# First-layer expert weights by DMA per slot in place of copies by VectorE

**Profile.** The page is one execution under the profiler, slowest core; times in us unless marked ns, Lnnn a source line. Parts: engine busy times, 40 slices in busy tenths (PEclk is TensorE's granted clock), DMA queues, the critical chain, the costliest instruction groups (busy, mean ns, idle before and its releaser), DMA issues.

```text
span 576.2 us, 13083 instructions
## 1 busy us (share of the span) xinstructions
PE 465.9 (81%) x3793; PEld 448.6 (78%) x3793; DVE 432.9 (75%) x1819; ACT 327.0 (57%) x902; POOL 358.7 (62%) x354
## 2 busy tenths in 40 slices
PE   2768999999998898988868889999998889888000
PEld 2668989999898888888757878999998888788000
DVE  4575796989898897877585785445479899889775
ACT  3133446453645436664445556677788888888433
POOL 2374645464544468777776377767777777377770
PEclk9797999999999989798987999999999999999555
DMA  7798887888789783666826245666856777586641
GB/s 197 251 315 265 285 257 268 267 279 262 274 260 307 219 301 131 233 201 199 240 98 207 79 143 161 179 180 168 228 157 182 219 212 210 158 225 174 176 127 42
DMA packets 127572, 120.04 MB, mean 208 GB/s; under 512 B 8432, under 2 KB 111120, under 8 KB 127376
## 3 DMA queue, kind: packets, MB, share of 16 engines
q1 hardware_dynamic: 117568, 101.73, 56.8%
q0 software_dynamic: 8192, 16.79, 10.3%
q10 hardware_dynamic: 1744, 0.69, 0.7%
HBM read 69.37 MB, written 41.94 MB: 193 GB/s over the span
## 4 chain that ended last, share of the span: by engine, by line
PE 34%; DVE 28%; issue 12%; DMA 10%; ACT 9%; POOL 4%; SPq 1%; DVEq 1%; POOLq 0%; ACTq 0%
PE AG L712 11%; DMA adj_st<-in_adj 7%; PE AG L538 6%; PE AG L731 6%; POOL gath L480 4%; DVE vv L1112 4%; DVE st L1055 3%; PE TR L697 3%; PE GP L731 2%; ACT xn L797 2%; DVE sm L1103 2%; PE TR L731 2%; DVE mm_ L1128 2%; ACT hid L980 2%; DVE ysb L1407 2%
## 5 line engine op out<-in xcount | busy, mean ns | idle before, releaser
L470 POOL DMA_INDIRECT expert_inputs<-xhat,pos x128 | 125.8, 983 | 53.1 <-issue 38.6
L480 POOL DMA_INDIRECT gath<-expert_outputs,pos x128 | 126.0, 984 | 49.3 <-issue 47.3
L712 PE MATMUL AG<-w2b,hid 128*128 x768 | 122.5, 283 | 10.8 <-DVE ysb L1407 7.3
L712 PEld LDWEIGHTS AG<-w2b,hid 128*128 128x128 f32 x768 | 102.3, 194 | 15.6 <-issue 15.0
L538 PE MATMUL AG<-zp,mask_even 128*128 128x258 f32 (+1 forms) x512 | 80.7, 302 | 10.1 <-DVE vv L1112 6.1
L980 ACT ACTIVATE hid<-AG,wc 128x128 f32<-128x128 f32 x224 | 70.2, 369 | 30.8 <-PE AG L731 30.7
L1407 DVE TENSOR_TENSOR ysb<-AG,w2b 128x128 f32<-128x128 f32 x192 | 54.6, 284 | 42.1 <-PE AG L712 40.9
L538 PE MATMUL AG<-zp,mask_odd 128*128 128x258 f32 (+1 forms) x512 | 80.5, 302 | 5.9 <-DVE vv L1112 3.7
L731 PE MATMUL AG<-xsT,wc 128*128 128x128 f32 x448 | 71.4, 283 | 15.2 <-ACT hid L980 9.9
L835 ACT ACTIVATE ee<-vv,neg 128x256 f32<-128x256 f32 x64 | 32.6, 509 | 81.0 <-DVE vv L1112 80.1
L538 PEld LDWEIGHTS AG<-zp,mask_even 128*128 128x128 f32 x512 | 68.5, 199 | 12.3 <-issue 11.0
(11 more groups left out here) (153 smaller groups left out, 945.9 us busy)
## 6 DMA issues: line engine op xcount, KB each, us to landing
adj_st<-in_adj SPq DMA_DIRECT2D x32, 1024.0 KB, 7.2
expert_inputs<-zero SPq DMA_DIRECT2D x48, 256.0 KB, 8.0
xs<-expert_inputs SPq DMA_DIRECT2D x48, 256.0 KB
expert_outputs<-ysb SPq DMA_DIRECT2D x48, 256.0 KB
xhat<-in_x SPq DMA_DIRECT2D x8, 512.0 KB, 8.2
residual<-x1b SPq DMA_DIRECT2D x8, 512.0 KB, 4.5
xhat<-xn SPq DMA_DIRECT2D x8, 512.0 KB
out<-h SPq DMA_DIRECT2D x16, 256.0 KB, 4.0
```

What stands on the lines that cost most here:

```text
L470: pool.indirect_dma_start(xs_d[g][:, :], bass.IndirectOffsetOnAxis(ap=pos[:, b, k, t:t + 1], axis=0), xhat2[:, b * T + t, :], None).then_i ...
L480: pool.indirect_dma_start(gath[c % 4][:, t * KSEL + k, :], None, y_d[g][:, :], bass.IndirectOffsetOnAxis(ap=pos[:, n // T, k, n % T:n % T ...
L712: m = nc.tensor.matmul(YB[r % 2][:, 0:H], hid[:, r % 4, half, :], w2b2[:, bass.ds(e, 1), half * H:(half + 1) * H] .rearrange("p o c -> p ( ...
```

**Timings so far.**

- time, median of 3 runs: 580.97 us (577.82 to 582.04)
- profiled execution: 577.94 us, span 576.2 us
- PE busy: 465.9 us (81%)
- VectorE (DVE) busy: 432.9 us (75%)
- ScalarE (ACT) busy: 327.0 us (57%)
- GpSimd (POOL) busy: 358.7 us (62%)
- DMA: 120.04 MB, mean 208 GB/s

**Task.**

```python
def conv(x, w_rel, w_root, b):
    out = jnp.einsum('bnd,de->bne', x, w_root) + b
    for r in range(2):
        agg = jnp.einsum('bij,bid->bjd', masks[r], x) / deg[r]
        out = out + jnp.einsum('bjd,de->bje', agg, w_rel[r])
    return out

gate_logits = x @ gate_w + gate_b
topk_vals, topk_idx = jax.lax.top_k(gate_logits, 2)
topk_w = jax.nn.softmax(topk_vals, axis=-1)
h = jax.nn.relu(jnp.einsum('bsh,ehf->bsef', x, w1) + b1)      # 16 experts, 128 -> 256
expert_out = jnp.einsum('bsef,efh->bseh', h, w2) + b2         # 256 -> 128
sel = jnp.take_along_axis(expert_out, topk_idx[..., None], axis=2)
y = x + jnp.sum(topk_w[..., None] * sel, axis=2)
return (y - mean(y)) / jnp.sqrt(var(y) + 1e-5) * gamma + beta

x = x + gnn(layernorm(x), ..., adj, adj)
x = x + ffn(layernorm(x), ...)
```

**Modification.** The table `w1b1` and VectorE's copies are gone. `wc` has 16 places, and SyncE fills one from DRAM for each slot, 128 x 256 f32 at the address of the slot's expert, twelve slots ahead, once TensorE has finished the slot that used the place before. SyncE and ScalarE load the expert numbers from `emap` into registers, sixteen at a time; ScalarE reads the first bias from `b1c` at an address from a register. SyncE's loads and stores of tokens, results and residuals keep their sizes, and are issued between the weight loads of a walk over the slots.

```diff
--- before.py
+++ after.py
@@ -40,8 +40,8 @@
     LEAD = 4
     C0 = O0[1] + LEAD
     CT = O0[NG] - C0
-    B1C, B2C = F, FH * H
-    WCOLS = F + FH
+    B2C = FH * H
+    NWC = 2 * OCT
     PW = N // PAIRS
     AGW = 2 * H + 2
 
@@ -148,15 +148,13 @@
 
         with ExitStack() as graph_phase:
 
-            graph_phase.enter_context(nc.sbuf_tensor("below_adj_st", [P, E * WCOLS - 2 * T * PW], f32))
             adj_st = graph_phase.enter_context(nc.sbuf_tensor("adj_st", [P, 2, T, PW], i32))
             mask = [graph_phase.enter_context(nc.sbuf_tensor("mask_even", [P, T, T, P], f32r)), None]
             mask[1] = graph_phase.enter_context(nc.sbuf_tensor("mask_odd", [P, T, T, P], f32r))
 
 
-        w1b1 = sb("w1b1", [P, E, WCOLS])
+        wc = sb("wc", [P, NWC, F])
         w2b2 = sb("w2b2", [P, E, FH * H + H])
-        wc = sb("wc", [P, OCT, WCOLS])
         hid = sb("hid", [P, 4, FH, P])
         ysb = sb("ysb", [P, 2, QT, H])
         stc = sb("stc", [P, QT, 6])
@@ -179,7 +177,8 @@
 
 
         conv_w_in, w_in = sem("conv_w_in"), sem("w_in")
-        w1_in, w2_in, b2_in = sem("w1_in"), sem("w2_in"), sem("b2_in")
+        wc_in = [sem(f"wc_in{n}") for n in range(NWC)]
+        w2_in, b2_in = sem("w2_in"), sem("b2_in")
         x_in = sem("x_in")
         xb_in = sem("xb_in")
         adj_in = [sem(f"adj_in{u}") for u in range(2)]
@@ -193,7 +192,7 @@
         dve_const = sem("dve_const")
         dve_self = sem("dve_self")
         pe_b1, pe_bias = sem("pe_b1"), sem("pe_bias")
-        act_b1, act_b1c = sem("act_b1"), sem("act_b1c")
+        act_b1 = sem("act_b1")
         pe_xT, pe_hT, pe_yT = sem("pe_xT"), sem("pe_hT"), sem("pe_yT")
         act_xT, act_hT, act_yT = sem("act_xT"), sem("act_hT"), sem("act_yT")
         pe_z, act_zhi, dve_zlo = sem("pe_z"), sem("act_zhi"), sem("dve_zlo")
@@ -215,7 +214,7 @@
         dve_tiles = sem("dve_tiles")
         dve_gd, act_gp = sem("dve_gd"), sem("act_gp")
         pe_xsT, act_xsT = sem("pe_xsT"), sem("act_xsT")
-        dve_wc, pe_up, act_h = sem("dve_wc"), sem("pe_up"), sem("act_h")
+        pe_up, act_h = sem("pe_up"), sem("act_h")
         pe_y, dve_y = sem("pe_y"), sem("dve_y")
         dve_out = sem("dve_out")
         passed, passed_pool = sem("passed"), sem("passed_pool")
@@ -260,7 +259,7 @@
         block = ctx.enter_context(nc.Block())
 
         LAG = 2
-        AHEAD = 3
+        WLEAD = 12
         N_CONV, N_SMALL = 6, 5
         FIRST = 2
         N_DCONST = 11
@@ -304,6 +303,18 @@
                 if c < 2:
                     sp.wait_ge(x1_kept, 16 * NB)
                 sp.dma_start(uc[c % 2], x1_d[:, c * QT:(c + 1) * QT, :]).then_inc(x1_in[c % 2], 16)
+
+            def experts_of(s, n):
+
+                return nc.values_load_multi_w_load_instructions(
+                    emap[0:1, bass.ds(EPAD + s, n)], engines=(mybir.EngineType.SP,), min_val=0, max_val=E - 1,
+                    skip_runtime_bounds_check_because="place_tiles() clamps them to 0..E-1")[1]
+
+            def w1_load(s, e):
+
+                wait(sp, pe_up, s - NWC + 1)
+                sp.dma_start(wc[:, s % NWC, :], w1_d[bass.ds(e, 1), :, :].rearrange("e h f -> (e h) f"))\
+                    .then_inc(wc_in[s % NWC], 16)
 
             def clear(pieces):
 
@@ -348,7 +359,10 @@
             keep_x1(NB - 3)
             sp.wait_ge(dve_mask, NB * PAIRS)
             sp.wait_ge(act_mask, PAIRS)
-            sp.dma_start(w1b1[:, :, 0:F], w1_d.rearrange("e h f -> h e f")).then_inc(w1_in, 16)
+            sp.wait_ge(dve_tiles, 1)
+            of_next = list(experts_of(0, WLEAD))
+            for q in range(WLEAD):
+                w1_load(q, of_next[q])
             keep(NB - 3)
             sp.wait_ge(pe_ag, pair_no(1, NB - 1, PAIRS))
             w2_v = w2_d.rearrange("e (c p) h -> c p e h", p=P)
@@ -374,20 +388,32 @@
                 dst = out_v[:, bass.ds(c * QT, QT), :]
                 sp.dma_start(dst, oc[:, u, :, :]).then_inc(o_out[u], 16)
 
-            def oct_io(o, g, u=None, following=None):
-
-
-
-                g3, g4 = following or (g, g)
-                if g3 < NG:
-                    xs_load(2 * o + 3, g3, 1)
-                y_store(2 * o, g, 0)
-                if g4 < NG:
-                    xs_load(2 * o + 4, g4, 0)
-                if u is not None:
-                    out_store(o - C0 - 2, u)
-                    x1_load(o - C0)
-                y_store(2 * o + 1, g, 1)
+            def oct_io(o):
+
+                g = max(g for g in range(NG) if O0[g] <= o)
+                if o % 2 == 0:
+                    of_next[:] = experts_of(o * OCT + WLEAD, min(2 * OCT, (O0[NG] - o) * OCT - WLEAD))
+                for r in range(OCT):
+                    s = o * OCT + r
+                    if s + WLEAD < O0[NG] * OCT:
+                        w1_load(s + WLEAD, of_next[o % 2 * OCT + r])
+                    if r == 2 and o > 0:
+                        y_store(2 * o - 1, max(k for k in range(NG) if O0[k] <= o - 1), 1)
+                    if r == 2:
+                        if 2 * o + 3 < 2 * O0[NG]:
+                            xs_load(2 * o + 3, max(k for k in range(NG) if O0[k] <= o + 1), 1)
+                    if r == 6:
+                        y_store(2 * o, g, 0)
+                        if o + 2 in O0[1:NG]:
+                            arrived(O0.index(o + 2))
+                        if o + 2 < O0[NG]:
+                            xs_load(2 * o + 4, max(k for k in range(NG) if O0[k] <= o + 2), 0)
+                    if r == 7 and o >= C0 + 2:
+                        out_store(o - C0 - 2, o % 2)
+                        x1_load(o - C0)
+                    if s == 7:
+                        keep(NB - 1)
+                        keep_x1(NB - 1)
 
             def arrived(g):
 
@@ -399,19 +425,14 @@
             sp.dma_start(w2b2[:, :, B2C:B2C + H], b2_d.partition_broadcast(P)).then_inc(b2_in, 16)
             keep(NB - 2)
             xs_load(2, 0, 0)
-            keep(NB - 1)
-            keep_x1(NB - 1)
-            for g in range(NG):
-                start, end = O0[g], O0[g + 1] - 2
-                for o in range(start, end):
-                    if o == C0 - 2:
-                        x1_load(0)
-                        x1_load(1)
-                    oct_io(o, g, o % 2 if o >= C0 + 2 else None)
-                if g + 1 < NG:
-                    arrived(g + 1)
-                for u in range(2):
-                    oct_io(end + u, g, u if end >= C0 + 2 else None, following=(g + u, g + 1))
+            for o in range(O0[NG]):
+                if o == EARLY:
+                    sp.wait_ge(dve_tiles, NG)
+                if o == C0 - 2:
+                    x1_load(0)
+                    x1_load(1)
+                oct_io(o)
+            y_store(2 * O0[NG] - 1, NG - 1, 1)
             for c in range(CT - 2, CQ):
                 out_store(c, c % 2)
                 if c + 2 < CQ:
@@ -724,12 +745,12 @@
                     if t == 0:
                         pe.wait_ge(act_xsT, o * 2 + u + 1)
                     s = o * OCT + r
-                    pe.wait_ge(dve_wc, s + 1)
+                    pe.wait_ge(wc_in[s % NWC], 16 * (s // NWC + 1))
                     wait(pe, act_h, s - (1 if early or tight else 3))
                     bank = UPB[r % 2 if early else r % 4]
                     for half in range(FH):
                         m = nc.tensor.matmul(bank[:, half * P:(half + 1) * P],
-                                             wc[:, r, half * P:(half + 1) * P],
+                                             wc[:, s % NWC, half * P:(half + 1) * P],
                                              xsT[:, u, t * P:(t + 1) * P], start=True, stop=True)
                     m.then_inc(pe_up, 1)
                     if s == LAG:
@@ -888,10 +909,6 @@
                         slot_evac(0, 0)
                         for u in range(2):
                             y_evac(i - 2, u)
-                    if p == 2 and not conv1:
-                        act.wait_ge(dve_mask, NB * PAIRS)
-                        act.wait_ge(act_mask, PAIRS)
-                        nc.scalar.activation(w1b1[:, :, B1C:B1C + FH], b1c[:], ACT.Copy).then_inc(act_b1c, 1)
                     if conv2:
                         exps(pair_no(1, i, p), p % 2)
                     if p == 0 and at > 1:
@@ -971,14 +988,22 @@
             NORMED = {5: (0,), 6: (1,), 7: (2, 3)}
 
             def oct(o, last=False, early=False):
+
+                if o % 2 == 0:
+                    of_two[:] = nc.values_load_multi_w_load_instructions(
+                        emap[0:1, bass.ds(EPAD + o * OCT, 2 * OCT)], engines=(mybir.EngineType.Activation,),
+                        min_val=0, max_val=E - 1,
+                        skip_runtime_bounds_check_because="place_tiles() clamps them to 0..E-1")[1]
                 for r in range(OCT):
                     s = o * OCT + r
+                    e = of_two[o % 2 * OCT + r]
                     act.wait_ge(pe_up, s + 1)
```

(28 more changed lines are left out.)

**After the run.** New time over old: 1.018, so slower.

The kernel with the change takes 589.4 us (median of 4 runs, 585.58 to 593.21), against 579.39 us before: the ratio is 1.018, with a 95% interval of 1.013 to 1.023. The profiled execution took 588.48 us, with a span of 586.7 us.

The account below looks back on a forecast made before the run. No engine alone bounded 370 to 540 us before; with the change DMA would: 120 us held plus 58 for weights is 178 in 170, 8 to about 19 us too many, covering VectorE's 8 to 12. Forecast 594 us, range 569 to 622.

Parts of the forecast that it names:

- VectorE's relief: Expert slots from 435 us on: VectorE loses one copy a slot, 305 ns each; 8 to 12 us off without other cost.
- the next engine: ScalarE, close behind VectorE from 435 us on with 31.29 and 30.24 of 35 us busy.
- weights by DMA bind the stage: Expert slots, 370 to 540 us: DMA work of 178 us in 170, 8 to about 19 us too many.
- 0.41 us of DMA time a slot: Weight loads, 370 to 540 us: 128 packets over 16 engines at an estimated 52 ns; 58 us for some 141 slots.
- a ceiling of 94 to 100%: DMA engines, 370 to 540 us: 8 us too many if none ever idled, about 19 if they reach 94%.
- The step that was left without a price: Expert slots: ScalarE loads sixteen expert numbers into registers every second group of eight slots; no size given.

**Why the time was near the forecast and the reason was not.**

**The main cause.** The change is slower because SyncE and ScalarE each load sixteen expert numbers into registers for every two groups of eight slots, and each load stops its engine's queue for about 4 us. With one load on each engine in place of thirteen and twelve, its registers used in turn (so with weights and biases of other experts), the kernel took 568.27 us; the change took 589.4 us and the kernel before 579.39 us. What is left of the change then, weights by DMA, VectorE freed and SyncE's new order together, is a gain of 1.5% (ratio 0.985, 0.979 to 0.992), most of it in the first 32 of the 192 slots: they took 44.3 us in place of 53.2.

**How the loads cost.** ScalarE can take no result of TensorE's while it loads, so TensorE waits: 19.4 us for `hid`, ScalarE's result, ahead of the second layer, against 3.3 us in the kernel before and 0.8 us with one load on each engine. Ahead of both layers it waits for `hid` for 25.7 us, against 13.2 and 12.0 us. SyncE, which issues every DMA of this stage but the gathers and scatters, falls behind, so that stores of results go out late and VectorE finds no free buffer. Without ScalarE's loads alone the kernel took 584.1 us, and VectorE's waits for stores rose from 11.7 to 37.6 us (in an execution of 589.92 us); without SyncE's alone it took 588.37 us, and those waits were gone but TensorE still waited for ScalarE; without both, 567.71 us. The two engines load at nearly the same moment (436.7 and 437.2 us in one pair, and at most 1.8 us apart in the other loads of sixteen numbers), so the losses lie over each other and taking away one shows little.

**Step by step.** For VectorE's relief from 435 us on, 8 to 12 us were forecast if nothing else cost. No run measured it alone: with one load on each engine the last six pairs of groups went from 116.3 to 112.8 us, 3.5 us less, but with all of the weight traffic still there. ScalarE, the next engine, was the named reason for a small gain, and it is 30.97 us busy of 35 in that kernel from 435 to 470 us.

The step that failed is the one that carried the sum: that weights by DMA bind the stage. Without register loads and with all of the weights moved, the kernel took 567.71 us, less than before. The step was sized at 0.41 us of DMA time a slot, and a ceiling of 94 to 100% was put on the DMA engines. With an eighth of the weight traffic, the DMA share between 435 and 505 us fell from 0.93 to 0.73, so from 65.1 to 51.1 us, for about 53 and 55 slots (nine matmuls each); that is 0.30 us less a slot, and I estimate 0.35 us for the whole of it. With that, the 141 slots that the kernel before passes between 370 and 540 us would want 49 us and not 58, and the stage 169 of its 170 us. The ceiling was wrong too: without register loads the share was 1.01 and 1.06, at up to 330 GB/s. While the loads are there, seven eighths of the traffic cost 6.5 us (582.85 us without them), and 7.6 us where SyncE alone loads (584.1 and 576.54 us); taking out all loads but one on each engine gave 21.1 us. The forecast of 594 us was 13 us above the 580.97 us of before; 10 us came, and they came with the loads: that the two are so near is luck.

The step that was left without a price is the loads: the prediction said that ScalarE now loads sixteen numbers every second group, and went on. The rows to price them by were in the trace of the kernel before (1.64 us at the median for TensorE's, of sixteen numbers, and 1.68 us for VectorE's, of 21), and even those would have been too low for these two engines. SyncE, whose queue was idle for 159.7 us of the stage and had 192 issues and thirteen loads added, was not counted at all. And an early gain was missed: the first 32 slots took 44.2 us in place of 53.2. Before, a wait of 6.10 us for a load of tokens stands in the chain of waits there, and with SyncE's new order the chain has none; that this order is the cause was not tried by itself.

**What stays open.** The kernels without loads also lack the operations that turn the numbers into addresses (24.1 us on both queues, against 90.0 us of loads), and no run separates the two. On ScalarE the trace does: in the change, ScalarE's results come late at the slot behind a load (4.6 us after the one before, in place of 1.6 to 2.0 us with one load), and at the other slots no more than 0.2 us a pair of groups is lost, though the operations stand at every slot. On SyncE (6.4 us) their part stays open. How much the weight traffic costs once the loads are gone was not run either.

**What to carry to other kernels.**

Count the instructions that a change adds to a queue for control (register loads, addresses, issues) like those that compute: the busy time of an engine doesn't show them, and a queue that waited for most of a stage may have none of that slack left. Read what a register load takes on the engine that is to do it, and consider loading away from the moment when others wait, which was not run here. When two causes lie over each other in time, undo both before ruling out either.

**What the runs showed of the hardware.**

A register load's time goes by the count of numbers and by the engine. In the kernel after, on SyncE, 4 numbers took 0.87 us, 12 took 2.82 and 16 took 3.26 to 4.42 us; on ScalarE 16 took 3.57 to 4.81 us, on TensorE 1.10 to 2.06 us and on VectorE 1.10 to 1.66 us. An eighth of the weight traffic changed the median on SyncE only from 3.72 to 3.57 us. The Trainium skill, in "Runtime: NRT & Kernel Launch", section "Instruction fetch mechanics", puts register loads by TENSOR_LOAD, told there of loads from HBM, at about 200 ns for each register, also in bulk. Here the numbers lie in SBUF: SyncE, with 0.20 to 0.28 us a number, is near that figure, ScalarE, with 0.22 to 0.30, at it or above, and TensorE and VectorE, with 0.07 to 0.13, are below it.

The DMA share can pass 1: 1.06 from 435 to 505 us without register loads. So the packets of one engine overlap in the records, and a share of 0.95 is no proof that the engines are at their end: there the change moved 295 GB/s, and the kernel without register loads 330.
